# Order of the first loads in two attention layers, and a feed-forward that takes its first tiles for four batches first

**Profiler page.** How to read it: one execution, slowest core, us unless ns; L and a number is a source line. 1 busy time by engine, 2 the same in 40 slices (tenths; PEclk the granted TensorE clock), 3 DMA queues, 4 the chain that set the end, 5 groups by cost and what they waited for, 6 DMA issues and landing times. The chain is left out here.

```text
span 3147.3 us, 51042 instructions
## 1 busy us (share of the span) xinstructions
PE 2965.6 (94%) x17957; PEld 2717.3 (86%) x17957; DVE 1740.2 (55%) x4283; ACT 1663.3 (53%) x4137; POOL 1165.7 (37%) x987
## 2 busy tenths in 40 slices
PE   5999999997899979899999999999999999999599
PEld 4888888996788868899999999889999999999487
DVE  5899898886466663444444444554444444444531
ACT  3888887886355534345445454335444444544250
POOL 3233332222544221545445444513445454453200
PEclk8999999998899989999999999999999999999799
DMA  6533343322766557544444344375444344342111
GB/s 181 142 102 94 92 109 114 104 87 85 216 171 190 145 164 193 119 102 113 100 100 123 94 118 102 87 191 134 115 107 115 86 114 112 91 109 61 35 55 54
DMA packets 334282, 363.70 MB, mean 116 GB/s; under 512 B 197916, under 2 KB 257480, under 8 KB 334032
## 3 DMA queue, kind: packets, MB, share of 16 engines
q1 hardware_dynamic: 334032, 360.45, 43.0%
HBM read 274.45 MB, written 85.93 MB: 115 GB/s over the span
## 5 line engine op out<-in xcount | busy, mean ns | idle before, releaser
L2506 DVE TENSOR_TENSOR wide_pc_l<-wide_C,wide_pc_h 128x448 fp32r<-128x448 f32 x256 | 159.8, 624 | 381.9 <-ACT wide_pc_h L2154 381.9
L2294 PE MATMUL wide_A<-wide_ctx_h,wide_wk_l 128*128 128x376 f32 x1024 | 346.7, 339 | 1.3 <-POOL wide_ctx_l L2048 1.3
L2480 DVE SCALAR_TENSOR_TENSOR wide_k_l<-wide_A,wide_vecs,wide_k_h 128x375 fp32r<-128x375 f32 x256 | 155.5, 607 | 344.8 <-ACT wide_k_h L2123 344.8
L2294 PE MATMUL wide_A<-wide_ctx_l,wide_wk_h 128*128 128x376 f32 x1024 | 344.3, 336 | 0.0
L2294 PE MATMUL wide_A<-wide_ctx_h,wide_wk_h 128*128 128x376 f32 x1024 | 343.9, 336 | 0.0
L906 DVE CUSTOM_DVE_ANT_0 gqa_probs<-gqa_S,gqa_mask 112x375 f32<-112x375 f32 x512 | 278.7, 544 | 105.5 <-PE gqa_S L726 103.5
L536 ACT ACTIVATE gqa_probs<-gqa_probs,gqa_neg_max 112x375 f32<-112x375 f32 x512 | 311.3, 608 | 23.5 <-DVE gqa_neg_max L906 23.5
L2123 ACT ACTIVATE wide_k_h<-wide_A,wide_vecs 128x375 fp32r<-128x375 f32 x256 | 146.8, 573 | 296.1 <-PE wide_A L2294 293.4
L2280 PE MATMUL wide_C<-wide_pt_h,wide_nat_l 125*128 125x448 f32 x768 | 286.3, 373 | 15.2 <-DVE wide_pc_l L2506 12.6
L525 ACT ACTIVATE gqa_pt_h<-gqa_T 125x336 fp32r<-125x336 f32 x512 | 230.8, 451 | 104.4 <-PE gqa_T L734 102.9
L2280 PE MATMUL wide_C<-wide_pt_h,wide_nat_h 125*128 125x448 f32 x768 | 282.9, 368 | 0.0
(11 more groups left out here) (424 smaller groups left out, 8278.8 us busy)
## 6 DMA issues: line engine op xcount, KB each, us to landing
wide_ctx_raw<-ctx_transposed SPq DMA_DIRECT2D x64, 752.0 KB, 6.2
wide_nat_raw<-in_ctx SPq DMA_DIRECT2D x64, 750.0 KB
wide_q<-wide_queries SPq DMA_DIRECT2D x64, 448.0 KB, 13.1
mha_k_s<-mha_keys SPq DMA_DIRECT2D x96, 188.0 KB, 3.3
wide_queries<-wide_pt_h SPq DMA_DIRECT2D x64, 224.0 KB, 2.4
wide_queries<-wide_pt_l SPq DMA_DIRECT2D x64, 224.0 KB, 3.0
wide_o<-wide_appended SPq DMA_DIRECT2D x64, 224.0 KB, 6.0
gqa_q_s<-gqa_queries SPq DMA_DIRECT2D x128, 84.0 KB
```

What stands on the lines that cost most here:

```text
L2294: last = pe.matmul(A[t % 2][:, 0:KEYS], l[:, c, cols], r[:, c, :], start=c == 0 and k == 0, stop=c == DC - 1 and k == 2)
L2480: vec.scalar_tensor_tensor(k_l[:, t, 0:S], A[t % 2][:, 0:S], vecs[:, n // LAYER, c:c + 1], k_h[:, t, 0:S], ALU.add, ALU.subtract).then_inc ...
L2506: vec.tensor_tensor(w_pc_l[:, c, :, cols], C[c % 2][:, 0:4 * L].rearrange("p (j l) -> p j l", j=4), w_pc_h[:, c, :, cols], ALU.subtract).t ...
```

**Timings so far.**

| what | before |
|---|---|
| median of 3 runs | 3164.49 us (3161.3 to 3167.39) |
| the profiled execution: its time, its span | 3149.41 us, 3147.3 us |
| TensorE busy, its granted clock | 2965.6 us (94%), 0.975 |
| VectorE, ScalarE, GpSimd busy | 55%, 53%, 37% |
| TensorE waits for gqa_k_s from gqa_keys | 17.2 us, once |
| TensorE waits for mha_k_s from mha_keys | 9.7 us in 4 waits, the longest 3.6 |
| TensorE waits in turn(b) for mlp_rows | 15.3 us in 7 waits |
| TensorE waits for mlp_b_rows | 7.8 us, once |
| one load of gqa_q_s from gqa_queries; of one query store, each of its parts | 84 KB; 224 KB |
| granted clock, 40 to 57 us, 57 to 63, 63 to 70, 70 to 80 | 0.57, 0.50, 0.75, 1.00 |
| granted clock, 800 to 817 us, 817 to 830, 830 to 845 | 1.00, 0.61, 0.99 |
| granted clock, 2945 to 2973 us, 2973 to 3000 | 0.50, 0.91 |

**Reference program.**

```python
x = L0(x, ctx, mask)        # grouped attention: 32 query heads of 16, 8 key heads; layer norm after
x = L1(x, ctx, mask)        # the same with other weights
x = L2(x, ctx, mask_keys)   # gated: 16 heads of 32; the context is normalised before keys and values
x = L3(x, ctx)              # two attentions with 16 heads of 128, then the feed-forward:
h = layer_norm(x) * scale + offset
x = x + gelu(h @ w_fc1 + b_fc1) @ w_fc2 + b_fc2
```

**Change tried.** In the grouped layers' code, the order in which SyncE issues the first transfers is another: behind the first four query stores come the query load of stack 0, the key store, the key load of stack 0, both loads of stack 1, and only then the context store of batch 1, the load of its successor's rows and stacks 2 and 3. In the gated layer, each of the eight query tiles has a place of its own (the last four in `h_h` and `h_l`, which hold the rows of batches 0 to 3), each load of a query stack waits for its own tile alone, the stores of the last four query tiles are issued behind the key stores, and stack 3 of batch 0 is loaded directly behind stack 2, ahead of the output weights. In the feed-forward, the turned rows go through five PSUM banks instead of two, four tiles of w_fc1 are held split instead of two, the products of tiles 0 to 3 with batches 0 to 3 come first (two of them ahead of the turns of batches 4 to 7), then tiles 0 to 3 with batches 4 to 7, then the rest as before. The buffer of raw w_fc2 tiles has two places instead of three.

```diff
@@ -335,14 +335,16 @@
                 store_queries(u)
+            load_stacks(0, 0, False)
+            store_keys(0)
+            load_stacks(0, 0, True)
+            load_stacks(0, 1, False)
+            load_stacks(0, 1, True)
             store_context(1)
-            for t in range(4):
+            load_rows(2)
+            for t in range(2, 4):
                 load_stacks(0, t, False)
-            store_keys(0)
-            for t in range(4):
                 load_stacks(0, t, True)
-                if t == 1:
-                    load_rows(2)
             load_wo(0, 0)
@@ -1164,7 +1166,7 @@
         qk_landed = [sem(f"qk_landed{t}") for t in range(4)]
-        q_stored = [sem(f"q_stored{place}") for place in range(4)]
+        q_stored = [sem(f"q_stored{u}") for u in range(8)]
         k_stored = [sem(f"k_stored{t}") for t in range(4)]
@@ -1217,13 +1219,13 @@
-        place_of = (0, 1, 2, 3, 0, 1, 2, 0)
-        stores_of = [[u for u in range(8) if place_of[u] == place] for place in range(4)]
-
         def query_parts(u):
-            if place_of[u] == 3:
+            if u >= 4:
+                cols = slice((u - 4) * 4 * L, (u - 3) * 4 * L)
+                return tuple(h[:].rearrange("p b c l -> p (b c l)")[:, cols] for h in (h_h, h_l))
+            if u == 3:
                 return tuple(k[:].rearrange("p t k -> p (t k)")[:, 0:4 * L] for k in (k_h, k_l))
-            return ((q_h[:], q_l[:]), (o_h[:], o_l[:]), (qx_h[:], spread[:, 0:4 * L].bitcast(F32R)))[place_of[u]]
+            return ((q_h[:], q_l[:]), (o_h[:], o_l[:]), (qx_h[:], spread[:, 0:4 * L].bitcast(F32R)))[u]
@@ -1269,7 +1271,7 @@
                                  src.rearrange("p (b l) -> p b l", b=4).bitcast(F32))\
-                      .then_inc(q_stored[place_of[u]], 16)
+                      .then_inc(q_stored[u], 16)
@@ -1282,8 +1284,7 @@
                 else:
-                    for place in range(4):
-                        sp.wait_ge(q_stored[place], 48 * len([u for u in stores_of[place] if u // 4 <= n // 4]))
+                    sp.wait_ge(q_stored[n // 4 * 4 + t], 48)
                 if k >= 2:
@@ -1305,28 +1306,32 @@
             load_weights(2)
-            for u in range(8):
+            for u in range(4):
                 store_queries(u)
-                if u == 5:
-                    load_context(1)
-                    for k in range(2):
-                        load_stacks(k, False)
+            for k in range(2):
+                load_stacks(k, False)
+            load_context(1)
             for k in range(4):
...
                     load_stacks(k, True)
+            for u in range(4, 8):
+                store_queries(u)
             for n in range(B):
...
                 if n == 0:
+                    load_stacks(3, False)
+                    load_stacks(3, True)
                     load_weights(3)
...
                     store_keys(4 * n + 4)
-                load_stacks(4 * n + 3, False)
-                load_stacks(4 * n + 3, True)
+                if n:
+                    load_stacks(4 * n + 3, False)
+                    load_stacks(4 * n + 3, True)
                 if n + 1 < B:
...
@@ -1398,9 +1403,8 @@
                 act.wait_ge(q_ready, u + 1)
-                earlier = stores_of[place_of[u]].index(u)
-                if earlier:
-                    act.wait_ge(q_stored[place_of[u]], 48 * earlier)
+                if u >= 4:
+                    act.wait_ge(q_ready, 4)
                 act.activation(query_parts(u)[0], query_bank(u)[:, 0:4 * L], ACT.Copy).then_inc(q_hi, 1)
...
@@ -2694,9 +2698,12 @@
     HL = HB * L
-    WAYS = 3
+    WAYS = 2
+    AHEAD = 4
+    ORDER = [(t, half) for half in range(2) for t in range(AHEAD)] + [(t, half) for t in range(AHEAD, FT) for half in range(2)]
     with ExitStack() as ctx:
@@ -2712,7 +2719,7 @@
         w1_raw = sb("w1_raw", [P, 2, DC, 2 * P])
-        w1_h, w1_l = (sb(n, [P, 2, DC, P], F32R) for n in ("w1_h", "w1_l"))
+        w1_h, w1_l = (sb(n, [P, AHEAD, DC, P], F32R) for n in ("w1_h", "w1_l"))
         w2_raw = sb("w2_raw", [P, WAYS, D])
@@ -2724,6 +2731,9 @@
+
+        def row_bank(b):
+            return R[1 + b % 5]
         (norm_landed, b2_landed, b1_landed, b1_turned, b1_made, power_made, stat_made, moment_made, var_ready, rstd_ready,
...
@@ -2783,10 +2794,10 @@
                 act.wait_ge(w1_landed[t // 2 % 2], 16 * (t // 4) + 16)
-                if t >= 2:
-                    act.wait_ge(fc1_ready, 2 * t - 2)
+                if t >= AHEAD:
+                    act.wait_ge(fc1_ready, ORDER.index((t - AHEAD, 1)) + 1)
                 half = slice(t % 2 * P, t % 2 * P + P)
-                act.activation(w1_h[:, t % 2], w1_raw[:, t // 2 % 2, :, half], ACT.Copy).then_inc(w1_hi, 1)
+                act.activation(w1_h[:, t % AHEAD], w1_raw[:, t // 2 % 2, :, half], ACT.Copy).then_inc(w1_hi, 1)
...
@@ -2830,25 +2855,25 @@
                 pe.wait_ge(rows_made, b + 1)
-                if b >= 2:
-                    pe.wait_ge(rows_lo, b - 1)
+                if b >= 5:
+                    pe.wait_ge(rows_lo, b - 4)
                 for c in range(DC):
-                    last = pe.transpose(A[b % 2][:, c * L:(c + 1) * L], rows[:, b % 2, c * P:(c + 1) * P],
+                    last = pe.transpose(row_bank(b)[:, c * L:(c + 1) * L], rows[:, b % 2, c * P:(c + 1) * P],
                                         ident[0:L, 0:L])
...
-            def first(t, half):
-                k = 2 * t + half
+            def first(k):
+                t, half = ORDER[k]
                 pe.wait_ge(w1_lo, t + 1)
-                if k < 2:
-                    pe.wait_ge(rows_lo, B)
-                else:
+                if half == 0 or t < AHEAD:
+                    pe.wait_ge(rows_lo, HB * half + HB)
+                if k >= 2:
                     pe.wait_ge(gelu_done, k - 1)
                 four = slice(half * HB, half * HB + HB)
-                terms = [(l[:, t % 2, c, :], r[:, four, c, :]) for c in range(DC)
+                terms = [(l[:, t % AHEAD, c, :], r[:, four, c, :]) for c in range(DC)
                          for l, r in ((w1_l, in_h), (w1_h, in_l), (w1_h, in_h))]
                 for m, (l, r) in enumerate(terms):
-                    mm = pe.matmul(A[half][:, 0:HL], l, r, start=m == 0, stop=m == len(terms) - 1)
+                    mm = pe.matmul(A[k % 2][:, 0:HL], l, r, start=m == 0, stop=m == len(terms) - 1)
                 mm.then_inc(fc1_ready, 1)
@@ -2868,11 +2893,17 @@
             pe.transpose(R_b1[:, 0:FT], b1_rows[:], ident[0:FT, 0:FT]).then_inc(b1_turned, 1)
-            for b in range(B):
+            for b in range(HB):
                 turn(b)
-            for t in range(FT):
-                first(t, 0)
-                first(t, 1)
+            first(0)
+            first(1)
+            turn(4)
+            turn(5)
+            first(2)
+            turn(6)
+            turn(7)
+            for k in range(3, len(ORDER)):
+                first(k)
             pe.wait_ge(b1_made, 1)
@@ -2903,42 +2934,60 @@
...
             row(1)
+            split_w1(0)
+            turned(0)
+            row(2)
+            turned(1)
+            row(3)
+            split_w1(1)
+            turned(2)
+            turned(3)
             statistics(1)
-            split_w1(0)
-            split_w1(1)
-            for b in range(B):
-                turned(b)
-                if b + 2 < B:
-                    row(b + 2)
-            for t in range(FT):
-                low(t, 0)
-                low(t, 1)
-                if t + 2 < FT:
-                    split_w1(t + 2)
-                elif t + 1 < FT:
+            split_w1(2)
+            row(4)
+            row(5)
+            low(0)
+            turned(4)
+            row(6)
+            split_w1(3)
+            turned(5)
+            row(7)
+            low(1)
+            turned(6)
+            low(2)
+            turned(7)
+            for k in range(3, len(ORDER)):
+                low(k)
+                t, half = ORDER[k]
+                if half == 0:
+                    continue
+                if t + AHEAD < FT:
+                    split_w1(t + AHEAD)
+                elif t == FT - AHEAD:
                     split_w2(0)
+                elif t == FT - AHEAD + 1:
                     split_w2(1)
```

**Effect.** Run time stayed within half a per cent, down by 0.33%.

| | before | after |
|---|---|---|
| median of 9 runs each | 3165.6 us (3160.54 to 3170.09) | 3152.34 us (3146.07 to 3158.88) |
| ratio, 95% interval | | 0.9967 (0.9956 to 0.9977) |
| profiled execution's span | 3147.3 us | 3155.7 us |
| TensorE busy, its granted clock | 2965.6 us, 0.975 | 2969.6 us, 0.975 |
| wait for gqa_k_s from gqa_keys | 17.2 us | 10.4 us |

The account below looks back on a forecast made before the run. TensorE, busy for 94% of the span, was taken as the bound, so time moves only where it idles or runs at its lower clock. Gains of 8 + 1 + 9.5 = 18.5 us gave 3146 us, range 3135 to 3154 us.

Parts of the forecast that it names:

- Grouped layer, 8 us: Grouped layer's start: two query loads instead of eight ahead of the key store, first score near 49 us, 8 us less.
- Gated layer, 1 us: Gated layer's first batch: earlier first keys save 3.5 and some 2 us, late stack 2 returns nearly all; net 1 us.
- some 2 us behind it: Gated layer, stack 1: TensorE starts some 2 us earlier, as two query tiles' stores no longer precede the first keys.
- a new wait of some 7 us: Gated layer, stack 2: load issued at 827 us behind twelve query stores, TensorE wants it near 826; some 7 us wait.
- Feed-forward, 9.5 us: Feed-forward's start: four of 32 products done before the last four batches are ready near 2974 us; net 9.5 us less.
- 1 us of new order: Feed-forward: about 1 us lost to the new order, taken off the 10 us from four early products.
- perhaps a little clock: Feed-forward: a possible small extra gain from TensorE's clock, given no size.

Follow-up runs that it names:

- the last two: Kernel after with output weights split later and first layer norm's vectors later, ratio 0.9974; kernel after with gated stack 2 and next mask row ahead, ratio 0.9960.

**Why the prediction was wrong: the direction held, the gain was too large.**

The prediction was 18.5 us less, as 3146 us: 8 from the grouped layer, 1 from the gated, 9.5 from the feed-forward. Measured were 3152.34 us and a ratio of 0.9967, which is 10.4 us less (7.3 to 13.9). That ratio, put on the 3164.49 us from which the forecast started, is 3154.05 us, the upper edge of the range of 3135 to 3154 us.

**The main cause of the gain is the feed-forward.** With its edits alone the kernel took 14.8 us less (9.8 to 19.9), and with the two orders of loads alone 4.4 us more (1.3 to 7.3); together that is the 10.4 us less of the whole change. In all six traces that have the new feed-forward it takes 192.7 to 193.3 us, in the two with the old one 205.6 and 205.8. For the two orders of loads the prediction had a gain of 9 us; what it had too much lies there.

**Grouped layer, 8 us: this step failed.** The step was that key stacks which come earlier let the whole layer end earlier by as much. The first part of it held: the first score came at 51.1 us instead of 57.3 (49 was forecast). But the prediction followed only the wait that ended, not the next transfer that the engines feeding TensorE would run into. ScalarE met the output weights at 71.2 us and they were ready at 79.0, where before it met them at 78.5 and they were there. TensorE stood for 7.1 us, and the gated layer started at 768.3 us instead of 766.0. That this wait is only the first of several was shown by splitting the weights six slots later: the wait went, TensorE was 6.6 us ahead of the kernel after at the first product with these weights (104.6 us against 111.2), and ScalarE then waited 6.1 us for a query store to land, until 117.4 us. The kernel before did the same copy at 116.55 us, after a wait of 0.6 us for the same store. So the old order already stood at a transfer there, and a head start could only lengthen the wait. The gated layer started at 766.4 us. In all six traces with the new order of loads the first score came at 50.1 to 51.2 us and the gated layer started at 765.3 to 768.3 us; with the old order the two traces have 57.3 and 57.4 us, and 766.0 and 765.3 us. Most of the wait for the first keys was slack in front of these transfers; the prediction treated the work behind that wait as free to move with it.

**What makes the transfers late is only partly settled.** The query store could not come earlier because SyncE works in program order: with the weights split later its tile was ready at 98.2 us, but SyncE first waited until 91.5 us for a key store to land (90.6 before) and then issued other loads up to 106.1 us (104.9 before). That leaves the key store. Issued 6 us earlier, right behind 1.5 MB of rows and context, it took 10.2 us to land instead of 3.3. The Trainium skill ("DMA: Bandwidth & Descriptors", section "Queues, rings and completion order") says that each DMA engine consumes descriptors in ring order. That fits a small store that waits behind large ones (10.2 us against 3.3), but no run here took the large ones away. Nor were all the queues full: from 84 to 91.5 us, while the store was out, the 16 DMA engines were busy for 0.15 to 0.20 of the time, so at most a few of them had work at a time. Two loads of 224 KB moved out of the way brought 1.1 us at the key stacks and nothing at the end, which speaks against the sum of the bytes as the pace; the order behind large transfers is argued and was not tried alone.

**Gated layer, 1 us: the mechanism held, the sum of it did not.** The prediction said that TensorE gains 3.5 us at the first score and some 2 us behind it, and that twelve query stores ahead of stack 2 give it back in a new wait of some 7 us. By these terms the layer loses 1.5 us; the 1 us of gain does not follow from them. The trace shows a first score without its wait of 3.5 us and a new wait of 5.2 us for stack 2, whose load was issued 59.1 us into the layer, against 57.6 before and 61.0 forecast; the ninth score runs 67.9 us into the layer instead of 67.0. With stack 2 issued ahead of the stores that wait went, but VectorE then waited 10.2 us for a mask row and TensorE 9.5 us; with the mask ahead as well TensorE waited 10.6 us for a key stack. The layer took 360.6 and 365.2 us in these two, against 359.0 and 356.2 with the old order. In both trials the transfers bound it again, and the reordering picked another one to be last. With both orders alone the gated layer took 362.2 us, which is most of the 4.4 us that this kernel lost; but over the four traces that have exactly the new order it took 356.7 to 362.2 us, so a difference of 3 us in one trace is not evidence. Why both orders alone are slower, and not merely no faster, stays open.

**Feed-forward, 9.5 us: the mechanism held, two terms were mis-sized.** The forecast had four products done when the last four batches were ready, for 10 us less 1 us of new order, those batches ready no earlier than before, and perhaps a little clock. Measured were 12.5 us. In these terms:

- Products out of the way, 8.8 us (9 forecast). The first product came 15.2 us into the stage, where the forecast had 15.5. Three were done when the last of TensorE's turns was over, 3 x 70.79/29 = 7.3 us. The fourth started then, 29.0 us into the stage, and ran for 1.5 us before the last four batches were ready.
- Clock, 2.4 us ("perhaps a little" forecast). The 32 products took 80.52 us before, and 32 x 70.79/29 = 78.1 at the pace of the last 29 after. Before, the granted clock was 0.50 in the first 5 us of the products; after, such a stretch of 5 us was there too, but it fell on the first products, ahead of the wait for the other batches, and the last 29 ran at 1.00.
- Last four batches ready earlier, 1.1 us (nothing forecast): 30.5 us into the stage instead of 31.6, although VectorE now had five more steps of 0.6 us ahead of that point.

These three terms make 12.3 of the 12.5 us. The last one hides a larger one that the prediction didn't see. VectorE's steps on the rows were shorter. GpSimd adds the second bias to `X`; before, it did this between the batches, and after, the edit `pool.wait_ge(rows_lo, B)`, which the diff above leaves out, lets it start only behind all of them. VectorE and GpSimd in the kernel before:

```profile
2963.16 1.44 DVE L2898 SCALAR_TENSOR_TENSOR mlp_rows<-X,mlp_moments,mlp_gamma 112x512 f32<-112x512 f32 x1
```

```profile
2962.79 1.27 POOL L2780 TENSOR_TENSOR X<-X,mlp_b 112x512 f32<-112x512 f32 x1 [1.42 <-DVE mlp_rows L2901]
```

and in the kernel after, where GpSimd's eight adds begin at 2993.02 us:

```profile
2986.62 0.74 DVE L2929 SCALAR_TENSOR_TENSOR mlp_rows<-X,mlp_moments,mlp_gamma 112x512 f32<-112x512 f32 x1
```

```profile
2993.02 12.08 POOL L2791 TENSOR_TENSOR X<-X,mlp_b 112x512 f32<-112x512 f32 x8 [11.10 <-issue]
```

The same instruction on the same shapes takes 1.44 us beside GpSimd's add and 0.74 without it; its median over the eight batches fell from 1.33 to 0.75 us. The kernel before alone shows it too: there the instruction took 0.75 us on the first batches, ahead of GpSimd's adds. The second instruction on the rows, which does not read `X`, took 1.63 us twice beside the adds and 0.75 otherwise:

```profile
2955.05 1.63 DVE L2901 SCALAR_TENSOR_TENSOR mlp_rows<-mlp_rows,mlp_rstd,mlp_beta 112x512 f32<-112x512 f32 x1
```

Added up, the adds cost VectorE some 5 us in the kernel before (an estimate from these durations). The Trainium skill ("SBUF — State Buffer", section "Who interferes with whom") says that a VectorE instruction with two SBUF inputs contends with a GpSimd one that reads SBUF, and that the loser waits for the whole instruction. The trace agrees: GpSimd's add runs from 2962.79 to 2964.06, and VectorE's instruction, begun at 2963.16, ends at 2964.60, 0.5 us after it. This contention stood in the rows before and would have been worth its own term. How the stage would do without that edit was not tried.

**What to carry to other kernels.**

A wait that a change removes is worth only what the next bound leaves. Before a head start is counted, follow each engine forward to the next instruction that needs a transfer, and compare when it would get there with when that transfer lands: here ScalarE came at 71.2 us to weights that landed at 79.0.

Where transfers are issued in order and some are always just in time, a reordering moves the last wait and seldom removes it. Moving TensorE's work into time in which it had to wait anyway, as the feed-forward's first products did, held in every trace that had it.

When a step of VectorE is on the critical path, look at what GpSimd does beside it, on the same tile or on another: the same instruction took 1.44 us beside GpSimd's add and 0.74 us without it.

**What was not expected.**

The length of the two wide layers, the same code everywhere, went from 1816.5 to 1833.7 us in the first six traces of the table, and to 1850.4 and 1856.8 in the last two, whose kernel before was slower as well. It is more than the effect that was measured. Only the lengths of the touched stages, or ratios from several runs side by side, could show 10 us in 3150.

Issuing the same transfers does not always take the same time: the eight loads of the output weights took SyncE 3.73 us before and 6.70 us after, when they were issued 0.9 us later and right behind eight loads of stacks. That the fuller queues made the difference is likely and was not tried.
